# Attention in two halves of float16: the high half of the exponentials rounded from SBUF one tile later, and GpSimd's low halves by single key tiles

**Profile.** How to read it: one execution, slowest core, us unless ns; L and a number is a source line. 1 busy time by engine, 2 the same in 40 slices (tenths; PEclk the granted TensorE clock), 3 DMA queues, 4 the chain that set the end, 5 groups by cost and what they waited for, 6 DMA issues and landing times.

```text
span 488.6 us, 14635 instructions; the slowest of 8 cores (486.6 to 488.6 us)
## 1 busy us (share of the span) xinstructions
PE 465.7 (95%) x5387; PEld 288.3 (59%) x5387; DVE 326.5 (67%) x602; ACT 384.8 (79%) x722; POOL 304.7 (62%) x170
## 2 busy tenths in 40 slices
PE   7999999999899999899989899989999999999997
PEld 4454666567655666556565446765677556666564
DVE  3888685797669947726576876966764688573044
ACT  4957778889889998995549677889988889979730
POOL 7654577567666787783014565775587667878830
PEclk9999999999999999999989999999999999999999
DMA  7900140010000400200000100200100002000004
GB/s 205 298 18 9 33 134 3 22 24 3 2 1 23 132 2 3 67 2 3 1 1 1 44 1 24 67 2 3 36 9 3 3 23 68 2 4 2 1 24 150
DMA packets 10836, 17.76 MB, mean 36 GB/s; under 512 B 1424, under 2 KB 5776, under 8 KB 10768
## 3 DMA queue, kind: packets, MB, share of 16 engines
q1 hardware_dynamic: 10768, 16.83, 12.1%
HBM read 10.50 MB, written 2.10 MB: 26 GB/s over the span
## 4 chain that ended last, share of the span: by engine, by line
PE 77%; ACT 10%; issue 6%; DVE 3%; DMA 2%; POOL 1%; SPq 1%; ACTq 0%; DVEq 0%; POOLq 0%
PE g_bank L649 19%; PE s_bank L727 10%; PE s_bank L728 9%; PE m_bank L667 7%; PE o_bank L746 5%; PE o_bank L747 5%; PE o_bank L748 5%; ACT p_hi L1032 4%; ACT p_f L1031 4%; PE g_bank L682 3%; PE o_bank L667 2%; PE s_bank L682 2%; PE g_bank L781 2%; PE o_bank L936 2%; DMA x_f<-x 2%
## 5 line engine op out<-in xcount | busy, mean ns | idle before, releaser
L559 POOL TENSOR_TENSOR p_lo<-p_f,p_hi 128x1024 f16<-128x1024 f32 x126 | 270.9, 2153 | 119.7 <-ACT p_hi L1032 119.2
L1031 ACT ACTIVATE p_f<-s_bank 128x512 f32<-128x512 f32 x256 | 155.6, 608 | 46.7 <-PE s_bank L728 42.3
L1032 ACT ACTIVATE p_hi<-s_bank 128x512 f16<-128x512 f32 x256 | 156.2, 610 | 0.0
L1157 DVE TENSOR_REDUCE maxes<-m_bank 128x1 f32<-128x512 f32 x182 | 121.4, 684 | 36.9 <-PE m_bank L667 35.8
L727 PE MATMUL s_bank<-q_a,k_a 128*128 128x512 f16 x256 | 97.1, 379 | 9.0 <-ACT p_hi L1032 5.7
L746 PE MATMUL o_bank<-v,p_hi 128*128 128x65 f16 x960 | 99.2, 194 | 1.6 <-DVE o_pair L1178 0.8
L747 PE MATMUL o_bank<-v,p_hi 128*128 128x64 f16 x960 | 99.4, 193 | 0.0
L748 PE MATMUL o_bank<-v,p_lo 128*128 128x65 f16 x960 | 99.0, 193 | 0.0
L728 PE MATMUL s_bank<-q_b,k_b 128*128 128x512 f16 x256 | 96.9, 378 | 0.0
L746 PEld LDWEIGHTS o_bank<-v,p_hi 128*128 128x128 f16 x960 | 88.4, 97 | 11.5 <-issue 3.9
L747 PEld LDWEIGHTS o_bank<-v,p_hi 128*128 128x128 f16 x960 | 88.0, 99 | 7.2
(11 more groups left out here) (244 smaller groups left out, 755.4 us busy)
## 6 DMA issues: line engine op xcount, KB each, us to landing
w_in<-w_qkv SPq DMA_DIRECT2D x5, 768.0 KB, 7.3
x_f<-x SPq DMA_DIRECT2D x8, 256.0 KB, 7.7
proj_in<-w_proj SPq DMA_DIRECT2D x4, 512.0 KB, 5.7
k_b<-k_a SPq DMA_DIRECT2D x16, 128.0 KB, 2.3
q_a<-q_a SPq DMA_DIRECT2D x16, 128.0 KB, 2.3
out<-y SPq DMA_DIRECT2D x7, 256.0 KB, 2.5
y<-w_qkv SPq DMA_DIRECT2D x2, 768.0 KB, 12.6
w_in<-w_qkv SPq DMA_DIRECT2D x4, 192.0 KB, 5.6
```

The costliest lines, as they stand in the source:

```text
L559: pool.tensor_tensor(p_lo[:, u % 2, mt:mt + 2, :], p_f32[:, j % RING, :].rearrange("p (t n) -> p t n", t=2), p_hi[:, u % 2, mt:mt + 2, :], ...
L1031: act.activation(p_f32[:, j % RING, half_cols(T % 2)], s[:, :], ACT.Exp, scale=EXP_SCALE)
L1032: act.activation(p_hi[:, u % 2, T % MT, :], s[:, :], ACT.Exp, scale=EXP_SCALE).then_inc(p_made, 1)
L1157: dve.tensor_reduce(maxes[:, h, mh, nt:nt + 1], m[:, :], AX.X, ALU.max).then_inc(max_read, 1)
```

**Old kernel.**

- time, median of 3: 490.33 us (490.13 to 490.35)
- profiled execution, its own time: 490.14 us
- its span on the slowest core: 488.6 us (486.6 to 488.6 over the cores)
- TensorE busy: 465.7 us, 95%
- ScalarE busy: 384.8 us, 79%
- VectorE busy: 326.5 us, 67%
- GpSimd busy: 304.7 us, 62%
- chain of waits, by engine: TensorE 77%, ScalarE 10%, issue 6%, VectorE 3%, GpSimd 1%
- chain of waits, the two exponentials: `p_hi` (L1032) 4%, `p_f32` (L1031) 4%

**Reference program.**

```python
# layer 0 (layer 1 normalises first, has biases, and adds its input at the end)
qkv = einsum('oc,bcn->bon', w_qkv, xf).reshape(B, 3, nh, hd, N)
q, k, v = qkv[:, 0], qkv[:, 1], qkv[:, 2]
attn = einsum('bhdn,bhdm->bhnm', q, k) * scale
attn = softmax(attn, axis=-1)
out = einsum('bhnm,bhdm->bhdn', attn, v).reshape(B, C, N)
out = einsum('oc,bcn->bon', w_proj, out)
return group_norm(out) * gamma + beta + x
```

**Modification.** The second exponential goes: `p_hi` is now a copy of `p_f32` with rounding to float16, from SBUF. ScalarE does it one slot late, in the order exponential T, rounding T-1. The bank is free after the only exponential (`exp_made`), and `p_made` counts the roundings. GpSimd takes single tiles of 512 columns, 126 in each layer, where it had 63 pairs of them; the waits on `p_rest` count tiles.

```diff
-        POOL_RESTS = ATT // 2 - 1
+        POOL_RESTS = ATT - 2
...
             def low_parts(L):
-                for j in range(POOL_RESTS):
-                    u, mt = (2 * j) // MT, (2 * j) % MT
-                    pool.wait_ge(p_made, L * ATT + 2 * j + 2)
-                    pool.tensor_tensor(p_lo[:, u % 2, mt:mt + 2, :],
-                                       p_f32[:, j % RING, :].rearrange("p (t n) -> p t n", t=2),
-                                       p_hi[:, u % 2, mt:mt + 2, :], ALU.subtract).then_inc(p_rest, 1)
+                for T in range(POOL_RESTS):
+                    u, mt = T // MT, T % MT
+                    pool.wait_ge(p_made, L * ATT + T + 1)
+                    pool.tensor_tensor(p_lo[:, u % 2, mt, :], p_f32[:, T // 2 % RING, half_cols(T % 2)],
+                                       p_hi[:, u % 2, mt, :], ALU.subtract).then_inc(p_rest, 1)
...
# TensorE, scores
                 if G >= 2:
-                    pe.wait_ge(p_made, G - 1)
+                    pe.wait_ge(exp_made, G - 1)
...
# TensorE, weighted_sum
-                    pe.wait_ge(p_rest, L * POOL_RESTS + (MT // 2) * (u + 1))
+                    pe.wait_ge(p_rest, L * POOL_RESTS + MT * (u + 1))
...
# TensorE, last_sum
-                elif mt % 2 == 0:
-                    pe.wait_ge(p_rest, L * POOL_RESTS + (MT // 2) * u + mt // 2 + 1)
+                else:
+                    pe.wait_ge(p_rest, L * POOL_RESTS + MT * u + mt + 1)
...
# TensorE, close: both waits
-                pe.wait_ge(p_made, (L + 1) * ATT - 1)
+                pe.wait_ge(exp_made, (L + 1) * ATT - 1)
...
-                pe.wait_ge(p_made, (L + 1) * ATT)
+                pe.wait_ge(exp_made, (L + 1) * ATT)
...
# ScalarE
-            def exps(L, T):
-                u, j, G = T // MT, T // 2, L * ATT + T
-                U, s = L * UNITS + u, s_bank[T % 2]
+            def exponentials(L, T):
+                j, G = T // 2, L * ATT + T
                 act.wait_ge(s_made, G + 1)
+                if j >= RING:
+                    act.wait_ge(p_rest, L * POOL_RESTS + T - 2 * RING + 1)
+                act.activation(p_f32[:, j % RING, half_cols(T % 2)], s_bank[T % 2][:, :], ACT.Exp, scale=EXP_SCALE)\
+                    .then_inc(exp_made, 1)
+
+            def round_p(L, T):
+                u = T // MT
+                U = L * UNITS + u
+                act.wait_ge(exp_made, L * ATT + T + 1)
                 if T % MT == 0 and U >= 2:
                     act.wait_ge(o_made, U - 1)
-                if T % 2 == 0 and j >= RING:
-                    act.wait_ge(p_rest, L * POOL_RESTS + j - RING + 1)
-                act.activation(p_f32[:, j % RING, half_cols(T % 2)], s[:, :], ACT.Exp, scale=EXP_SCALE)
-                act.activation(p_hi[:, u % 2, T % MT, :], s[:, :], ACT.Exp, scale=EXP_SCALE).then_inc(p_made, 1)
+                act.activation(p_hi[:, u % 2, T % MT, :], p_f32[:, T // 2 % RING, half_cols(T % 2)], ACT.Copy)\
+                    .then_inc(p_made, 1)
...
# ScalarE, attend
-                        exps(L, p * SLOTS + t)
+                        exponentials(L, p * SLOTS + t)
+                        if p or t:
+                            round_p(L, p * SLOTS + t - 1)
+                round_p(L, ATT - 1)
```

More of the change, by code:

```diff
@@ L341, in build_program @@
         late_shift_placed = sem("late_shift_placed")
-        s_made, p_made, p_rest, p_rest_last = sem("s_made"), sem("p_made"), sem("p_rest"), sem("p_rest_last")
+        s_made, exp_made, p_made, p_rest, p_rest_last = sem("s_made"), sem("exp_made"), sem("p_made"), sem("p_rest"), sem("p_rest_last")
         o_made, o_recip, o_read = sem("o_made"), sem("o_recip"), sem("o_read")
```

**Estimate beforehand.** TensorE works nearly all the time, ScalarE comes second, tied by two score banks. Bank gain, dearer roundings and the attention's end: -3.5 + 0.9 + 1.3 = -1.3 us, so 489.0 us, range 486.0 to 493.0.

**After the run.** Change in run time: +0.5%.

The changed kernel takes 492.34 us (median of 9 runs), the kernel before 490.03 us (9 runs): ratio 1.005, 95% interval 1.0037 to 1.0063. It is slower, by 2.3 us. Some executions of the kernels further down were disturbed, with some cores at a lower granted clock; the times and attentions given are those of undisturbed executions and cores.

The account below looks back on a forecast made before the run.

Parts of the forecast that it names:

- the waits for banks: TensorE's 16 stops for a score bank, 5.7 us in all; a bank freed one ScalarE operation earlier gets back at most these and unlisted gaps.
- the durations: Per operation: a rounding from SBUF 638 ns against 610 for the exponential; two single GpSimd tiles 2312 ns against 2153 a pair.
- the dearer roundings: ScalarE's roundings on the chain of waits, some 32 of them at 638 ns against 610, cost about 0.9 us.
- the gain: TensorE, running further ahead with banks freed earlier, gets back 3.5 us; where ScalarE is the limit the wait only moves.
- The end of the attention: Last sums of each layer wait: some 0.4 us for GpSimd, another 0.3 or so for a late last rounding; 1.3 us in the sum.
- a full GpSimd: At the attention's end 22 single tiles take 25.4 us of 25, so last sums wait some 0.4 us in each layer.
- a late last rounding: At the end of the attention, a last rounding that comes late costs another 0.3 us or so.
- The other way out: First quarter of each weighted sum waits for GpSimd, 0.1 us in 62 units, 6 us: 493 us; slower overall had chance 0.33.
- GpSimd's fixed cost: GpSimd's low parts: paid twice with single tiles, 2 x 1156 = 2312 ns against 2153 for a pair.

**Why the prediction was wrong.**

The prediction was a small gain, 489.0 us; the time was 492.34 us against 490.03 before, 2.3 us slower.

**The main cause.** TensorE waits for the last low part of a unit. A unit is eight key tiles, made in eight slots, 16 units in a layer. The weighted sum of a unit is made in four quarters; the first starts after the scores of slot 2 of the next unit and needs all eight low parts. In the changed kernel the last tile's rounding stands behind the next unit's first exponential, so that its low part ends 3.94 us after the start of the tile's exponential, against 3.42 before (mean of units 0 to 13 of both layers, core 0). TensorE's waits for low parts rose from 0.3 to 11.6 us, and GpSimd from 1% to 10% of the chain of waits. With the lag taken away for the last tile of each unit alone, the kernel took 489.83 us, level with the kernel before (ratio 1.0008, 0.9985 to 1.0032). With the lag kept and the sum asked for one slot later, it took 486.45 to 486.98 us, although the same move made the attention of the kernel before 2.2 us longer.

**What was right: the waits for banks.** The prediction said that a bank freed by the first exponential takes away up to 5.7 us of TensorE's waits. They fell from 5.7 to 0.6 us. What this is worth shows where the low parts are not in the way: with the sums moved one slot later in both kernels, the change shortens the two attentions by 4.7 us together. That is the whole change; the gain of the banks alone was not measured, and the single tiles on GpSimd, put alone into the kernel before, shortened its attentions by 0.8 us.

**What was right: the durations.** A rounding was put at 638 ns and took 633; a single low part was put at 1156 ns and took 1184. What the dearer roundings cost on the chain, put at 0.9 us, no run isolates. On ScalarE, where nothing is waited for, the next operation starts 0.52 us after a rounding from SBUF and 0.48 us after an exponential from PSUM. The Trainium skill, Perfetto Trace Analysis, section Optimizing Scalar/DVE Operations, gives ScalarE about 93 ns of data access per instruction from SBUF and 51 from PSUM. The difference, 42 ns, agrees with the 0.04 us here; the two figures themselves no run shows.

**The step that failed: the gain.** The prediction took 3.5 us of the 5.7 us of waits for banks as a gain and put the wait for low parts at every unit's first quarter at nothing, because the kernel before hardly waited there. But TensorE only went from one wait to the next. In the changed kernel 9.6 of the 11.7 us of waits for low parts (core 0) stand in units 9, 10, 12, 13 and 14 of each layer. In the kernel before, these are the units in which TensorE waited for a bank just before the sum, at the scores of slot 2, 2.8 us of its 5.6. Less the dearer roundings, the 3.5 us would have put the changed kernel about 1.3 us ahead in each layer before its end; at score 112 of the 128 of an attention, one in each slot, it was 0.7 and 0.4 us behind.

A small wait had been read as slack. Before, in 8 of the 28 units the sum started 0.25 to 0.26 us after the low part's end, the least that either kernel shows; in the changed kernel 12 units do, and 10 of them have a wait listed. So there was no time to spare in these units, and hardly any wait was listed because TensorE came late itself: in six of the eight it had waited 0.14 to 0.49 us for a bank just before. Freeing the banks sooner brings TensorE to the sum sooner, and the lag brings the low part later; both widen the same gap. The waits are not paid one for one: those for low parts grew by 11.3 us, those for banks shrank by 5.1, and the time rose by 2.3.

**The end of the attention: right in size, not in cause.** The prediction put 0.4 us for a full GpSimd and some 0.3 us for a late last rounding at the end of each attention (it added up 1.3 us, where twice 0.7 is 1.4). The changed kernel did fall behind by 0.7 and 0.8 us over the last 16 scores of the two layers. But GpSimd was not full there: it was busy 21.66 us of 25, where 25.4 had been forecast, and single tiles in the kernel before lost nothing there. After the last scores nothing was lost either, 21.2 us before and 21.1 after. With the last tile of each unit rounded at once the end still lost as much, so that lag does not explain this part; its cause is open.

**The other way out was near by luck.** The prediction named the wait at every unit's first quarter as the strongest way to the other side: 0.1 us in each of 62 units, 6 us, less the gain 493 us. That was the mechanism, but not its size. The kernel has 32 units, and in 30 of them the sum starts with such a first quarter; by 0.1 us each that is 3 us, and less the gain 489.8 us. The waits measured 11.6 us, about 0.4 us a unit, and only part of them was paid. That 493 lies close to 492.34 is luck.

**The two halves have opposite signs.** The lag ends a rounding 1.46 us later (2.56 us after the exponential's start against 1.10); the single tile shortens what follows by 0.94 us (1.38 against 2.32). Single tiles in the kernel before, without the lag, had the last low part ready 0.78 us sooner and shortened the attentions by 0.5 and 0.3 us in the one execution compared. Pairs with the lag took 514 us. So GpSimd's fixed cost, which the prediction charged to the change, is not what made it slower, though GpSimd then takes longer in all. The Trainium skill says in Perfetto Trace Analysis, section Optimizing Scalar/DVE Operations, that smaller instructions may let work be completed sooner where an engine isn't saturated but causes bubbles on others; it says so of ScalarE and VectorE, and here it held for GpSimd.

**What the chip did not tell apart.** With the last tile rounded at once, 6.0 us of waits for low parts remain. By the trace GpSimd is then busy with the tile before, and TensorE also asks sooner than in the kernel before; how the remainder splits between these two was not tried.

**What to carry to other kernels.**

Before a producer is moved back in an engine's order, look up who consumes its last piece and how much time lies between the piece's end and the consumer's start: a wait of 0.3 us can mean comfortable slack or none at all, and only the two starts tell which. When one wait of an engine is taken away, the next one behind it is met sooner, so the gain is bounded by the slack of that next one. A lag that spares an engine a wait on its own result is best kept inside a group and dropped at its last piece, where somebody is waiting, or the consumer is moved back with it. And the places where a rival would strike are counted in the program before they are priced: 30 first quarters, not 62.

**What the runs showed of the hardware.**

ScalarE pays for an operation on its own last result. With each rounding right behind its exponential, the rounding started 0.67 us after the exponential's start and the exponential took 0.58; with another tile's rounding in between, operations of 0.60 us started 0.48 us apart. That is 0.19 us for each of 256 tiles. The kernel without any lag was 1.46% slower than the kernel before; its attentions were 6.2 and 1.0 us longer, so the price was paid in one layer far more than in the other.

Single low parts on GpSimd start 1.12 us apart when queued, 2.23 us for two, and queued pairs 2.09 us apart: by starts the second instruction costs 0.14 us. By durations, 2 x 1.16 us against 2.13, it would be 0.19.
